# K products over the 154 key columns alone, with the context, the first q and the first mask handed over in parts

### Which function is being tuned?

```python
def attention(queries, keys, values, mask, Wq, Wk, Wv, Wo):      # keys = values = ctx
    q = einsum('bsd,hdk->bhsk', queries, Wq)                     # 16 heads of 32
    k = einsum('bsd,hdk->bhsk', keys, Wk)                        # 154 keys
    v = einsum('bsd,hdk->bhsk', values, Wv)
    attn = einsum('bhsk,bhtk->bhst', q, k) / sqrt(32)
    attn = where(mask == 0, -inf, attn)
    o = einsum('bhst,bhtk->bhsk', softmax(attn), v)
    return o_with_heads_side_by_side @ Wo.T

x = x + attention(layernorm(x), ctx, ctx, mask, Wq, Wk, Wv, Wo)  # x: 4 x 2048 x 512
x = x + ffn(layernorm(x))          # 512 -> 2048 -> 512, relu, LoRA experts by softmax gates
```

### What does the change do?

The K products multiply the first 154 context columns and not all 256. The context is loaded and split into halves in two parts, columns 0 to 153 at the start and columns 154 to 255 ahead of Wv; V waits for the part that it reads. Of the first keys VectorE writes the low half of four blocks and not of eight: each block of 32 rows of keys is there twice, at two places in the contracted dimension, once beside q's high half and once beside its low half, and the block beside q's low half keeps zeros as its low half. The first q is split in four pieces of 64 rows by 256 columns, ScalarE and VectorE in turn, each with a signal; the row statistics of the first 128 rows come behind it on VectorE. The first 128 rows of the mask are loaded and turned into a bias by themselves, ahead of unit 0, and the other 384 behind unit 0's scores are read.

```diff
+def ctx_cols(part):
+    return slice(KEYS, 2 * P) if part else slice(0, KEYS)
 def raw(ap):
...
     0: [("wq", 1), ("wk", 3)],
-    1: [("wq", 2), ("wv", 0), ("wv", 1), ("wv", 2)],
+    1: [("ctx", 1), ("wq", 2), ("wv", 0), ("wv", 1), ("wv", 2)],
     3: [("wv", 3), ("wq", 3), ("lora", 0)],
...
     1: [("centre", 2), ("stats", 0, 3), ("wq", 2)],
-    2: [("centre", 3)],
+    2: [("centre", 3), ("ctx", 1)],
     5: [("wq", 3), ("lora", 0)],
...
         loaded = {n: sem(f"{n}_loaded") for n in
-                  ["ctx", "wk0", "wk1", "wk2", "wk3", "wq0", "wq1", "wq2", "wq3", "wv", "wo", "xT1", "x1", "x1_again", "mask0", "mask1", "ar", "b",
+                  ["ctx0", "ctx1", "wk0", "wk1", "wk2", "wk3", "wq0", "wq1", "wq2", "wq3", "wv", "wo", "xT1", "x1", "x1_again", "mask_first", "mask0", "mask1", "ar", "b",
                    "wf01", "wf2", "wf3", "wf5", "wf8", "wf12"]}
...
         key0_hi, key0_lo = sem("key0_hi"), sem("key0_lo")
+        q0_hi, q0_lo = sem("q0_hi"), sem("q0_lo")
         zeros = sem("zeros")
...
+        def q0_piece(k):
+            return slice(k % 2 * HALF, (k % 2 + 1) * HALF), slice(k // 2 * 2 * P, (k // 2 + 1) * 2 * P)
         def placed(g):
...
                 sp.dma_start(wq_raw[:, 0, LO, :, :], Wq[:, 0, :, :]).then_inc(loaded["wq0"], 16)
-                sp.dma_start(ctx_raw[:, LO, :, :], ctx).then_inc(loaded["ctx"], 16)
+                sp.dma_start(ctx_raw[:, LO, :, ctx_cols(0)], ctx[:, :, ctx_cols(0)]).then_inc(loaded["ctx0"], 16)
                 sp.dma_start(wk_raw[:, 0, LO, :, :], Wk[:, 0, :, :]).then_inc(loaded["wk0"], 16)
...
                 sp.dma_start(xrow0[:, 0, :], x_rows[0, :, 0, :]).then_inc(x0_loaded[0], 16)
-                sp.dma_start(mask_in[:, 0, :, :], mask_rows[0]).then_inc(loaded["mask0"], 16)
+                sp.dma_start(mask_in[:, 0, 0, :], mask_rows[0, :, 0, :]).then_inc(loaded["mask_first"], 16)
                 for g in range(1, G):
...
                     sp.dma_start(wq_raw[:, g, LO, :, :], Wq[:, g, :, :]).then_inc(loaded[f"wq{g}"], 16)
+                    if g == 1:
+                        sp.dma_start(mask_in[:, 0, 1:SUB, :], mask_rows[0, :, 1:SUB, :]).then_inc(loaded["mask0"], 16)
                     sp.dma_start(xrow0[:, g, :], x_rows[0, :, g, :]).then_inc(x0_loaded[g], 16)
+                sp.dma_start(ctx_raw[:, LO, :, ctx_cols(1)], ctx[:, :, ctx_cols(1)]).then_inc(loaded["ctx1"], 16)
                 sp.dma_start(wv_raw[:, LO, :, :], Wv).then_inc(loaded["wv"], 16)
...
                             pe.wait_ge(*((lo["K"], 1) if p else (key0_lo, 1)))
-                        if s == 0:
+                        if u == 0:
+                            pe.wait_ge(q0_lo, p + 1)
+                        if u == 2 or (s == 0 and u > 0):
                             pe.wait_ge(lo["Q"], 2 * number(("Q", t, g)) - 1 + p)
...
                     if a[0] == "K":
-                        return [(wk[:, a[1], i, c, :], ctxT[:, j, c, :]) for c in range(C) for i, j in PARTS], 2 * P
+                        return [(wk[:, a[1], i, c, :], ctxT[:, j, c, ctx_cols(0)]) for c in range(C) for i, j in PARTS], KEYS
                     if a[0] == "Q":
...
                         pe.wait_ge(wlo["wq"], a[2] + 1)
+                    elif a[0] == "V":
+                        pe.wait_ge(wlo["ctx"], a[1] + 1)
                     elif a[0] == "PV":
...
                     elif what == "ctx":
-                        act.wait_ge(loaded["ctx"], 16)
-                        copy(ctxT[:, HI, :, :], ctx_raw[:, LO, :, :]).then_inc(whi["ctx"], 1)
+                        cols = ctx_cols(a[1])
+                        act.wait_ge(loaded[f"ctx{a[1]}"], 16)
+                        copy(ctxT[:, HI, :, cols], ctx_raw[:, LO, :, cols]).then_inc(whi["ctx"], 1)
                     elif what in ("wv", "wo"):
...
-                            act.wait_ge(bias_ready, TILES)
+                            act.wait_ge(bias_ready, TILES + 1)
                             act.wait_ge(keys_placed[G - 2], placed(G - 2))
...
                         g = a[2]
+                        if n == 1:
+                            for k in range(4):
+                                rows, cols = q0_piece(k)
+                                if k >= 2:
+                                    act.wait_ge(q0_lo, k - 1)
+                                copy(qT[rows, 0, k % 2, cols], psum[rows, cols]).then_inc(hi["Q"] if k >= 2 else q0_hi, 1)
+                            return
                         copy(qT[0:HALF, g % 2, 0, :], psum[0:HALF, :]).then_inc(hi["Q"], 1)
...
-                prepare(("ctx",))
+                prepare(("ctx", 0))
                 prepare(("wk", 0))
...
                     elif what == "ctx":
-                        dve.wait_ge(whi["ctx"], 1)
-                        less(ctxT[:, LO, :, :], ctx_raw[:, LO, :, :], ctxT[:, HI, :, :]).then_inc(wlo["ctx"], 1)
+                        cols = ctx_cols(a[1])
+                        dve.wait_ge(whi["ctx"], a[1] + 1)
+                        less(ctxT[:, LO, :, cols], ctx_raw[:, LO, :, cols], ctxT[:, HI, :, cols]).then_inc(wlo["ctx"], 1)
                     elif what == "wk":
...
                     elif what == "mask":
-                        mask_bias(a[1])
+                        mask_bias(a[1], 0, SUB)
                     elif what == "stats":
...
-                def mask_bias(t):
-                    dve.wait_ge(loaded[f"mask{t}"], 16)
-                    nc.vector.tensor_scalar(bias[:, t, :, :], mask_in[:, t, :, :], 0, MASKED,
+                def mask_bias(t, first, stop):
+                    dve.wait_ge(loaded["mask_first" if stop == 1 else f"mask{t}"], 16)
+                    nc.vector.tensor_scalar(bias[:, t, first:stop, :], mask_in[:, t, first:stop, :], 0, MASKED,
                                             ALU.is_equal, ALU.mult).then_inc(bias_ready, 1)
...
-                    if a != ("K", 0):
+                    if a != ("K", 0) and a[:3] != ("Q", 0, 0):
                         dve.wait_ge(hi[a[0]], 2 * n - 1 if a[0] == "Q" else n - 1 if a[0] == "K" else n)
...
                         if a[1] == 0:
-                            for nth, (place, rows) in enumerate(key_blocks(0)):
-                                dve.wait_ge(key0_hi, nth // 2 * 2 + 2)
+                            blocks = list(key_blocks(0))
+                            for h in range(HG):
+                                place, rows = blocks[2 * h + h // 2]
+                                dve.wait_ge(key0_hi, 2 * h + 2)
                                 last = less(place[:, LO, :], psum[rows, 0:KEYS], place[:, HI, :])
-                                if nth == HG - 1:
+                                if h == 1:
                                     last.then_inc(key0_lo, 1)
...
                         g = a[2]
+                        if n == 1:
+                            for k in range(4):
+                                rows, cols = q0_piece(k)
+                                other = q0_piece(k + 1)[0]
+                                dve.wait_ge(*((hi["Q"], k - 1) if k >= 2 else (q0_hi, k + 1)))
+                                less(qT[other, 0, k % 2, cols], psum[rows, cols], qT[rows, 0, k % 2, cols]).then_inc(
+                                    lo["Q"] if k >= 2 else q0_lo, 1)
+                            return
                         less(qT[HALF:P, g % 2, 0, :], psum[0:HALF, :], qT[0:HALF, g % 2, 0, :]).then_inc(lo["Q"], 1)
...
                         dve.wait_ge(probs_normed, u - DEPTH + 1)
-                    if u % UNITS == 0:
-                        dve.wait_ge(bias_ready, t + 1)
+                    if u % UNITS <= 1:
+                        dve.wait_ge(bias_ready, u + 1 if t == 0 else TILES + 1)
                     if u % UNITS < SUB:
...
                 prepare(("centre", 0))
-                prepare(("ctx",))
+                prepare(("ctx", 0))
                 prepare(("wk", 0))
...
                 take(("K", 0))
+                take(("Q", 0, 0, WHOLE))
                 prepare(("stats", 0, 0))
-                take(("Q", 0, 0, WHOLE))
-                prepare(("mask", 0))
+                mask_bias(0, 0, 1)
                 for u in range(ALL_UNITS):
                     read_scores(u)
+                    if u == 0:
+                        mask_bias(0, 1, SUB)
                     if u > 0:
```

### What does the profiler show before the change?

The page is one execution under the profiler, slowest core; times in us unless marked ns, Lnnn a source line. Parts: engine busy times, 40 slices in busy tenths (PEclk is TensorE's granted clock), DMA queues, the critical chain, the costliest instruction groups (busy, mean ns, idle before and its releaser), DMA issues.

```text
span 365.8 us, 4914 instructions; the slowest of 8 cores (362.4 to 365.8 us)
## 1 busy us (share of the span) xinstructions
PE 350.5 (96%) x1682; PEld 285.6 (78%) x1682; DVE 183.2 (50%) x567; ACT 158.2 (43%) x457; POOL 100.2 (27%) x123
## 2 busy tenths in 40 slices
PE   6689999999999999999999999999999999999995
PEld 6577887878888778888787777777787878787774
DVE  3789799998979984325434342422540101101023
ACT  2758999999878992304132222221310101010020
POOL 9157967868656581001101100000000000000000
PEclk9969999999999999999999999999999999999999
DMA  7974508000003050029900000000030000000003
GB/s 127 310 262 105 121 6 335 12 2 1 2 1 116 1 174 1 0 88 290 354 17 0 0 3 0 0 2 0 0 116 0 0 2 0 0 2 0 0 0 115
DMA packets 12215, 23.44 MB, mean 64 GB/s; under 512 B 960, under 2 KB 3264, under 8 KB 11712
## 3 DMA queue, kind: packets, MB, share of 16 engines
q1 hardware_dynamic: 12192, 23.14, 20.3%
HBM read 20.25 MB, written 2.10 MB: 61 GB/s over the span
## 4 chain that ended last, share of the span: by engine, by line
PE 74%; DVE 14%; DMA 3%; POOL 3%; ACT 3%; issue 3%; SPq 0%; DVEq 0%; POOLq 0%; ACTq 0%
PE bank L683 24%; PE bank L646 23%; PE bank L582 13%; DVE probs L1177 5%; PE bank L665 4%; DMA xT_raw<-xT 3%; PE bank L495 2%; PE bank L654 2%; DVE pT L1018 2%; PE bank L505 1%; ACT probs L906 1%; POOL normed L1396 1%; PE bank L613 1%; PE bank L560 1%; DVE stats L1083 1%
## 5 line engine op out<-in xcount | busy, mean ns | idle before, releaser
L1207 DVE SCALAR_TENSOR_TENSOR hid_pair<-bank,hid_pair 128x512 fp32r<-128x512 f32 x30 | 20.6, 691 | 123.9 <-ACT hid_pair L947 123.9
L947 ACT ACTIVATE hid_pair<-bank 128x512 fp32r<-128x512 f32 x30 | 17.8, 598 | 145.9 <-PE bank L654 145.9
L646 PE MATMUL bank<-xnT,wf_late 128*128 128x512 f32 x312 | 76.9, 394 | 0.0
L683 PE MATMUL bank<-wf_late,hid_pair 128*128 128x512 f32 x288 | 70.7, 392 | 0.0
L646 PEld LDWEIGHTS bank<-xnT,wf_late 128*128 128x128 f32 x312 | 58.5, 187 | 15.3
L683 PEld LDWEIGHTS bank<-wf_late,hid_pair 128*128 128x128 f32 x288 | 54.0, 188 | 12.1
L906 ACT ACTIVATE probs<-probs,neg_top 128x154 f32<-128x154 f32 x128 | 52.4, 415 | 4.6 <-DVE neg_top L1177 4.5
L1177 DVE CUSTOM_DVE_ANT_0 probs<-bank,bias,rstd 128x154 f32<-128x154 f32 x128 | 40.6, 373 | 4.2 <-PE bank L495 2.6
L1396 POOL TENSOR_TENSOR normed<-probs,inv_total 128x512 f32<-128x512 f32 x32 | 33.7, 1054 | 21.1 <-DVE inv_total L1186 20.7
L495 PE MATMUL bank<-keys,qT 128*128 128x308 f32 x128 | 27.7, 327 | 5.2 <-DVE qT L1018 3.3
L1327 POOL TENSOR_TENSOR rstd<-var_eps,minus_half 128x1 f32<-128x1 f32 x16 | 10.9, 681 | 79.7 <-DVE var_eps L1092 66.0
(11 more groups left out here) (124 smaller groups left out, 493.4 us busy)
## 6 DMA issues: line engine op xcount, KB each, us to landing
wf_late_raw<-Wf SPq DMA_DIRECT2D x2, 2048.0 KB, 20.9
out<-xrow SPq DMA_DIRECT2D x8, 256.0 KB, 2.2
wf_late_raw<-Wf SPq DMA_DIRECT2D x1, 1536.0 KB, 12.3
wq_raw<-Wq SPq DMA_DIRECT2D x4, 256.0 KB, 8.8
wk_raw<-Wk SPq DMA_DIRECT2D x4, 256.0 KB, 9.0
xT_raw<-xT SPq DMA_DIRECT2D x4, 256.0 KB, 10.4
xrow<-x SPq DMA_DIRECT2D x4, 256.0 KB, 9.0
wv_raw<-Wv SPq DMA_DIRECT2D x1, 1024.0 KB, 12.3
```

The lines of the kernel that those rows point to most:

```text
L646: pe.matmul(f1_bank[j % 2][:, :], wf(j, 0, i)[:, c * P:(c + 1) * P], xnT[:, k, c, :], start=(n == 0), stop=False)
L683: pe.matmul(y_bank[s][:, :], hid(j, i)[:, s * P:(s + 1) * P], wf(j, 1, k), start=(j == 0 and (i, k) == PARTS[0]), stop=False)
L947: nc.scalar.activation(hid(j, HI), f1_bank[j % 2][:, :], ACT.Relu).then_inc(h_hi, 1)
L1207: nc.vector.scalar_tensor_tensor(out=hid(j, LO), in0=f1_bank[j % 2][:, :], scalar=0.0, in1=raw(hid(j, HI)), op0=ALU.max, op1=ALU.subtract) ...
```

### How long did it take before?

| | |
|---|---|
| median of 3 runs | 368.72 us (367.9 to 368.84) |
| profiled execution | 368.0 us |
| span of its slowest core (core 4) | 365.8 us |
| spans of the eight cores | 362.4 to 365.8 us |
| mean granted TensorE clock, core 4 | 0.989 |
| TensorE busy, matmuls | 350.5 us, 96% |
| TensorE busy, weight loads | 285.6 us, 78% |
| VectorE busy | 183.2 us, 50% |
| ScalarE busy | 158.2 us, 43% |
| GpSimd busy | 100.2 us, 27% |
| hardware DMA queue | 23.14 MB, 20.3% of 16 engines' span |

### What happened to the run time?

New time over old: 1.0102, so slower.

The changed kernel takes 371.7 us (median of 4 runs, 371.2 to 373.9) against 368.34 us; the ratio is 1.0102, with a 95% interval of 1.0058 to 1.0147. It is slower by about 1%, where 0.4% faster was forecast. The profiled execution is the longest of the four (373.9 us); its cores had a mean granted clock of 0.985, against 0.987 to 0.989 in the other three. Its slowest core was core 0 (before, core 4). Of the page: span, TensorE's row and the granted clock in tenths, in 40 slices of 9.3 us.

The account below looks back on a forecast made before the run. The change was taken to act in the first 30 us, on the chain from xT's last transfer to K1 and K2, before TensorE is kept fed. 1.9 + 0.5 - 0.4 - 0.4 = 1.6 us, 368.7 to 367.1, range 365.4 to 368.6.

Parts of the forecast that it names:

- The first scores were to start 2.0 us earlier: At the start, halved key work, q ahead of the statistics and quarter pieces move the first scores from 20.10 to near 18.1 us.
- The statistics were to move by about 1.2 us: Statistics, their GpSimd power and wk's low halves come about 1.2 us later; K1 and K2 wait for them instead of M.
- the second scores were still to come 1.9 us earlier: After K1 and K2, the second scores come about 1.9 us earlier, the largest gain in the sum.
- K1 and K2 were to be 1 us shorter: The 24 matmuls of K1 and K2, at 154 columns and perhaps a better clock, may be 1 us shorter than 4.22.
- The shorter context load was to bring xT 0.5 us forward: Loads at the start: 204 KB less context gains at most 1 us, taken as 0.5 us because packets shrink to 616 bytes.
- the forecast's strongest way to a slower kernel: Small packets delay xT by 0.5 us; late statistics, mask and second context part add 1.3 us on VectorE: 370.0 us.
- The second context part was to cost 0.4 us: The second context part comes back on ScalarE and VectorE in busy steps, costing an estimated 0.4 us.
- The remaining mask and the next centring were to keep 0.4 us: VectorE starts the remaining mask and next centring hardly earlier, which keeps some 0.4 us of the gain.
- The rival that the lost clock in the first q product explains it all: Follow-up rival: the clock lost in the first q product costs the time; statistics put back would gain under 1 us.

### Why was the prediction wrong?

The forecast was 1.6 us faster; the kernel became 3.4 us slower (368.34 to 371.7, ratio 1.0102). The main cause is that TensorE waited longer and ran longer at the half clock ahead of unit 5's scores, through three parts of the change; at unit 5 it was 3.9 us behind, and at the last unit still 3.9. The row statistics put behind the first q made TensorE wait 2.5 us for a weight's low half on all eight cores. The K products narrowed to 154 columns ran behind that wait at the half clock for part of the time or all of it. And the second part of the context came into VectorE's chain. A core had the half clock for 10.2 us of the first 50 on average, against 3.8 before: on six cores the clock fell at 10.7 to 12.5 us, around the waits ahead of the first q product, and on all eight it fell within 2 us of the start of K1, at the end of the 2.5 us wait. With the statistics and the context put back the ratio was 1.0025; with the K products at 256 columns too it was 1.0000 (0.9984 to 1.0015). These three hold the whole loss. How it divides between them is less firm: with the statistics alone put back the interval (1.0040 to 1.0084), and with the context alone (1.0042 to 1.0075), overlaps that of the changed kernel (1.0058 to 1.0147), though both lie clear of the changed kernel with more filling products at its start (1.0092 to 1.0128).

Step by step:

- **The first scores were to start 2.0 us earlier.** Half right. They start 0.8 us earlier in the median of the cores (18.3 to 17.5). On the two cores that kept their clock through that stretch they start 1.4 and 2.6 us earlier, so the shorter path through VectorE was there. The q product ahead of it was taken as unchanged, but it took 4.2 to 5.5 us on six cores and not 3.0, as the clock had fallen. (The low halves of the keys were read as coming after q's product. On the core that was read they began at 15.49 us, while that product ran from 13.75 to 16.79, so part of their 2.62 us was hidden.)
- **The statistics were to move by about 1.2 us, so that K1 and K2 wait for wk's low halves, and the second scores were still to come 1.9 us earlier.** The wait was foreseen and its price was not. Statistics, power and wk's low half are one chain over VectorE and GpSimd that ends at TensorE. It now begins behind q, and wk's low half came 2.4 us later and not 1.2 (18.1 to 20.5 us in the median). TensorE stood still for 2.5 us, and the second scores came 1.8 us later (24.7 to 26.5). With only the statistics put back ahead of q they came at 23.1, and the ratio fell to 1.0062.
- **With 154 columns and perhaps a better clock, K1 and K2 were to be 1 us shorter.** This step failed most plainly. They took 4.6 us in the median, against 4.2 before. At the full clock the narrow products save 0.23 us in 24 (2.88 against 3.11 us); at the half clock 24 of them take 5.38 us, and eleven fit into 2 us whether they read 154 columns or 256. The kernel before with nothing but the narrow products was 0.55% slower: on one core its clock stayed at 0.50 from 20 to 30 us with TensorE's row busy throughout, where before the mean was 0.92. That the narrow products keep the clock down is shown; why they do is not. The Trainium skill's page "TensorE: Matmul & The Clock Gate" (What's actually happening) says that "the default state is throttled, and activity releases the throttle". The traces agree in that the waits and the narrow products went with 10.2 us at the half clock and their removal with 0.9; they also show those 10 us of a busy row with the clock still at the half.
- **The shorter context load was to bring xT 0.5 us forward.** It did not. The first q product started at 12.1 us and not 12.2, and with the context loaded whole it started at 11.9. Nor did packets of 616 bytes delay it, which was a part of the forecast's strongest way to a slower kernel; the other part, late statistics and the second context part in VectorE's chain, came about.
- **The second context part was to cost 0.4 us.** Too small. VectorE needs 0.84 to 1.33 us for it, in unit 2, just ahead of the scores and the q low halves that unit 4 waits for: from unit 3 to unit 4 took 4.4 us and not 3.6. With the context whole it took 3.3, and the ratio was 1.0058.
- **The remaining mask and the next centring were to keep 0.4 us.** No run sizes this by itself. VectorE took 0.23 us for the first 128 rows of the mask and 1.4 to 1.5 us for the other 384 on all eight cores, against 0.75 us for all 512 before; why is not shown.
- **A single core's rows.** The sum was taken from the slowest core of one execution, whose first scores started at 20.1 us. On the other seven they started at 17.7 to 18.8, so the typical core had less to win.

The rival that the lost clock in the first q product explains it all fell. With more filling products at the start that product was back at 3.0 to 3.2 us on every core, and the ratio was 1.0110: the 2.5 us wait behind it and the half clock in K1 and K2 remained. What the early scores are worth by themselves also came out. With the three costly parts undone they came 1.0 us early, but 0.2 us of it was left at unit 4, and the time was that of before. K1 then waited 1.0 us for GpSimd, which waited for ScalarE's high half of wk, and that came 1.1 us later than before as it stands behind the four pieces of q (read from the traces; no run undid the pieces); K3 waited 1.0 us and not 0.5 on seven of eight cores.

### What carries over to other kernels?

When a step moves ahead of another in an engine's list, follow what the overtaken step feeds, across engines, to the next wait of the engine that sets the end; here it cost a wait of 2.5 us on every core, while on six of the eight cores VectorE sat idle for 0.9 to 2.2 us ahead of the q pieces that were preferred. Before cutting columns from a product, look whether its spacing goes with the columns, and look at the granted clock on all cores: the narrow products saved 10 ns each at the full clock (0.23 us in 24), and with them alone the kernel became 2.0 us slower. Read such starts over all cores, since the slowest one of a single execution need not be typical.

### What was unexpected of the hardware?

- A product of 128 x 128 weights in fp32r gains little from fewer columns: 24 took 3.11 us at 256 columns and 2.88 us at 154, at the full clock, and at the half clock eleven fitted into 2 us at either width. The Trainium skill, "TensorE: Matmul & The Clock Gate" (Back-to-back issue gap), has the spacing set by the weight load and the matmul together; the trace agrees that the columns alone do not set it, as 40% fewer columns shortened it by 7%.
- The half clock can last while TensorE's row is busy 100% of the time: on one core of the kernel with narrow K products alone it lasted 10 us at 0.50, with 42 matmuls where the same core before had 60.
- Of the changed kernel's 32 core executions, those with a mean granted clock of 0.994 or more had a median span of 365.0 us (5 of them), and those at 0.985 or less 368.8 us (11). In the profiled execution all of the lost clock lies ahead of 50 us, apart from the last few microseconds of a core, and the 3.9 us that unit 5 starts late are still there at the last unit.
